# A graph layer's X1T evicted in two halves, its scale and bias columns computed on GpSimd

### What does this kernel compute?

```python
h = relu(layernorm(x))
x = x + ((1 + eps) * h + segment_sum(h[src], dst)) @ W + b            # first layer
h = relu(layernorm(x))
msg = relu(cat(h[dst], h[src], edge_attr, u[0]) @ W1.T + b1)          # second layer
x = x + relu(cat(h, segment_sum(msg, dst), u[0]) @ W2.T + b2)
```

### What does the change do?

X1T is evicted in two halves of 512 columns, each when its half of z is made, and TensorE waits for the halves in turn. VectorE keeps the reciprocal (RS); GpSimd computes RX and NMR from it, NMR by way of a new tile NM, the mean times `less_scale` (the negative of `self_scale`'s factor). GpSimd's first loop now has `coefs(i)` for i = -2 to 49, with the gathers of tile i + 5 behind it. VectorE takes a tile's own statistics ahead of the one-hots.

```diff
                 nc.vector.memset(self_scale[:, 14:22], 1.0)
+                nc.vector.tensor_tensor(less_scale[:, 0:8], eps1[:, 0:1].broadcast_to([P, 8]),
+                                        eps1[:, 1:2].broadcast_to([P, 8]), ALU.min)
+                nc.vector.memset(less_scale[:, 8:22], -1.0)
                 nc.vector.tensor_scalar(eps1[:, 3:4], eps1[:, 2:3], -1.0, None, ALU.add).then_inc(eps_link, 1)
...
                     if 0 <= t < NB:
-                        sp.wait_ge(x1t_ready, t + 1)
+                        sp.wait_ge(x1t_ready, 2 * t + 2)
                         sp.dma_start(x1t_dram[:, columns(t)], X1T[:, t % S_SLOTS, :]).then_inc(x1t_stored[t % S_SLOTS], 16)
...
             def fast_pool(pool):
-                for t in range(NB):
+                def fetch_x(t):
                     pool.wait_ge(pair_in[t % PAIR_SLOTS], 64 * (t // PAIR_SLOTS + 1))
...
                                             ALU.subtract).then_inc(rel_ready, 1)
+
+                def coefs(i):
+                    q = i % 2
+                    lo, hi = stat_range(i)
+                    if i + 2 < NB:
+                        pool.wait_ge(stat_x, i + 3)
+                    if i >= 1:
+                        pool.wait_ge(stat_x1, i)
+                    nc.gpsimd.tensor_tensor(NM[:, q, lo:hi], ST[:, q, lo:hi, 1], less_scale[:, lo:hi], ALU.mult)                      .then_inc(nm_made, 1)
+                    pool.wait_ge(rs_made, i + 3)
+                    pool.wait_ge(nm_made, i + 3)
+                    nc.gpsimd.tensor_tensor(RX[:, q, lo:hi], RS[:, q, lo:hi], self_scale[:, lo:hi], ALU.mult)                      .then_inc(rx_made, 1)
+                    nc.gpsimd.tensor_tensor(NMR[:, q, lo:hi], RS[:, q, lo:hi], NM[:, q, lo:hi], ALU.mult)                      .then_inc(nmr_made, 1)
+
+                for t in range(G_SLOTS):
+                    fetch_x(t)
+                for i in range(-2, NB + 1):
+                    coefs(i)
+                    if i + 2 + G_SLOTS < NB:
+                        fetch_x(i + 2 + G_SLOTS)
 
...
 
-                def coefs(i):
-                    q = i % 2
+                def inverse(i):
                     lo, hi = stat_range(i)
                     dve.wait_ge(sd_made, i + 3)
-                    nc.vector.reciprocal(RS[:, q, lo:hi], SD[:, q, lo:hi]).then_inc(rs_made, 1)
-                    dve.wait_ge(rs_made, i + 3)
-                    nc.vector.tensor_tensor(RX[:, q, lo:hi], RS[:, q, lo:hi], self_scale[:, lo:hi], ALU.mult)\
-                      .then_inc(rx_made, 1)
-                    dve.wait_ge(rx_made, i + 3)
-                    nc.vector.scalar_tensor_tensor(out=NMR[:, q, lo:hi], in0=ST[:, q, lo:hi, 1], scalar=-1.0,
-                                                   in1=RX[:, q, lo:hi], op0=ALU.mult, op1=ALU.mult).then_inc(nmr_made, 1)
+                    if i >= 0:
+                        dve.wait_ge(nmr_made, i + 1)
+                    nc.vector.reciprocal(RS[:, i % 2, lo:hi], SD[:, i % 2, lo:hi]).then_inc(rs_made, 1)
 
...
                 for i in range(-2, NB + 1):
+                    if i + 2 < NB:
+                        stats_own(i + 2)
                     if 0 <= i + 1 < NB:
                         onehots(i + 1)
                     if 0 <= i - 1 < NB:
                         stats_x1(i - 1)
-                    if i + 2 < NB:
-                        stats_own(i + 2)
                     if 0 <= i < NB:
...
                         fetched_h(i + 2)
-                    coefs(i)
+                    inverse(i)
 
...
                     if 0 <= i < NB:
-                        act.wait_ge(z_made, i + 1)
                         if i >= S_SLOTS:
                             act.wait_ge(x1t_stored[i % S_SLOTS], 16 * (i // S_SLOTS))
-                        nc.scalar.activation(X1T[:, i % S_SLOTS, :], ps[1][:, :], ACT.Identity,
-                                             bias=K[:, C_B0:C_B0 + 1]).then_inc(x1t_ready, 1)
+                        for half in range(2):
+                            act.wait_ge(z_made if half else z_left, i + 1)
+                            at = slice(half * HALF, (half + 1) * HALF)
+                            nc.scalar.activation(X1T[:, i % S_SLOTS, at], ps[1][:, at], ACT.Identity,
+                                                 bias=K[:, C_B0:C_B0 + 1]).then_inc(x1t_ready, 1)
 
...
                     if t >= 0:
-                        pe.wait_ge(x1t_ready, t + 1)
                         if t >= 2:
                             pe.wait_ge(h1_ready, t - 1)
                         for j in range(CHUNKS):
+                            if j % 4 == 0:
+                                pe.wait_ge(x1t_ready, 2 * t + 1 + j // 4)
                             last = nc.tensor.matmul(ps[2 + t % 2][:, j * P:(j + 1) * P],
...
                             at = slice(half * HALF, (half + 1) * HALF)
-                            last = nc.tensor.matmul(ps[1][:, at], w0s[:, :], RT[:, at], start=False, stop=True,
-                                                    skip_group_check=True)
-                        last.then_inc(z_made, 1)
+                            nc.tensor.matmul(ps[1][:, at], w0s[:, :], RT[:, at], start=False, stop=True,
+                                             skip_group_check=True).then_inc(z_made if half else z_left, 1)
 
                 pe.wait_ge(rt_left, NB)
                 pe.wait_ge(rt_right, NB)
-                pe.wait_ge(x1t_ready, NB)
+                pe.wait_ge(x1t_ready, 2 * NB)
                 pe.wait_ge(h1_ready, NB)
```

More of the change, by code:

```diff
@@ L86, in gnn_kernel @@
         self_scale = sb("self_scale", [P, STATS])
+        less_scale = sb("less_scale", [P, STATS])
         eps_ln = sb("eps_ln", [P, 1])
@@ L276, in gnn_kernel @@
             RX = fsb("RX", [P, 2, STATS])
+            NM = fsb("NM", [P, 2, STATS])
             NMR = fsb("NMR", [P, 2, STATS])
@@ L303, in gnn_kernel @@
             rx_made = sem("rx_made")
+            nm_made = sem("nm_made")
             nmr_made = sem("nmr_made")
@@ L310, in gnn_kernel @@
             rt_right = sem("rt_right")
+            z_left = sem("z_left")
             z_made = sem("z_made")
```

### What does the profiler show before the change?

The page is one execution under the profiler, slowest core; times in us unless marked ns, Lnnn a source line. Parts: engine busy times, 40 slices in busy tenths (PEclk is TensorE's granted clock), DMA queues, the critical chain, the costliest instruction groups (busy, mean ns, idle before and its releaser), DMA issues.

```text
span 1043.5 us, 16835 instructions
## 1 busy us (share of the span) xinstructions
PE 939.8 (90%) x4865; PEld 657.4 (63%) x4865; DVE 552.5 (53%) x1654; ACT 631.3 (60%) x1377; POOL 702.9 (67%) x743
## 2 busy tenths in 40 slices
PE   0399999999999999749999999999999999999997
PEld 0266666666666666527666766666666766667664
DVE  3599999999999999412222232223222322223221
ACT  0289999999999999814444443444444444444443
POOL 1677666666666667557777777777777777777710
PEclk9999999999999999959999999999999999999999
DMA  2569988888888887675777777777777777777752
GB/s 69 120 193 238 264 233 238 243 245 239 235 247 238 242 234 250 190 202 141 216 222 243 205 211 220 239 209 212 214 242 217 210 211 234 225 204 208 214 183 101
DMA packets 259630, 221.83 MB, mean 213 GB/s; under 512 B 66109, under 2 KB 229377, under 8 KB 259538
## 3 DMA queue, kind: packets, MB, share of 16 engines
q1 hardware_dynamic: 237170, 175.14, 57.2%
q0 software_dynamic: 22144, 45.40, 15.9%
q10 hardware_dynamic: 224, 0.20, 0.1%
HBM read 143.59 MB, written 77.07 MB: 211 GB/s over the span
## 4 chain that ended last, share of the span: by engine, by line
POOL 38%; PE 37%; issue 12%; ACT 7%; DMA 3%; DVE 0%; SPq 0%; POOLq 0%; ACTq 0%
POOL YG L454 21%; POOL YS L446 15%; PE ps L691 10%; PE ps L704 9%; ACT X1T L635 5%; PE pw L683 5%; PE ps L699 4%; PE ps L695 2%; POOL XG L437 2%; DMA YG<-h_scratch,pair_windows 2%; PE ps L745 2%; PE pw L763 1%; PE ps L740 1%; ACT H L610 1%; PE pw L782 1%
## 5 line engine op out<-in xcount | busy, mean ns | idle before, releaser
L437 POOL DMA_INDIRECT XG<-in_x_dram,pair_windows x245 | 244.3, 997 | 131.7 <-issue 61.8
L454 POOL DMA_INDIRECT YG<-h_scratch,pair_windows x245 | 252.9, 1032 | 87.5 <-issue 73.5
L446 POOL DMA_INDIRECT YS<-h_scratch,pair_windows x196 | 188.8, 963 | 62.5 <-issue 59.3
L579 DVE TENSOR_TENSOR XR<-ZR,XR 128x1024 f32<-128x1024 f32 x49 | 60.1, 1226 | 283.1 <-DMA XR<-x1t_scratch 253.2
L598 ACT ACTIVATE H<-XD,NMR,RX 128x128 f32<-128x128 f32 x392 | 164.0, 522 | 3.2 <-DVE NMR L505 1.8
L645 ACT ACTIVATE ZR<-ps,c_cols 128x1024 f32<-128x1024 f32 x49 | 54.6, 1114 | 166.5 <-PE ps L750 166.5
L610 ACT ACTIVATE H<-pw,NMR,RX 128x128 f32<-128x128 f32 x392 | 142.0, 473 | 1.1 <-DVE NMR L505 1.1
L691 PE MATMUL ps<-OH,HE 128*128 128x368 f32 (+1 forms) x392 | 126.1, 465 | 0.0
L745 PE MATMUL ps<-OH,M 128*128 128x368 f32 (+1 forms) x392 | 124.0, 459 | 0.0
L745 PEld LDWEIGHTS ps<-OH,M 128*128 128x128 f32 x392 | 74.5, 190 | 55.9 <-issue 23.4
L561 DVE TENSOR_SCALAR OHT<-DB,consts_sb 128x64 f32<-128x64 f32 x98 | 22.0, 282 | 158.2 <-DMA DB<-in_dst_dram 153.4
(11 more groups left out here) (93 smaller groups left out, 1571.6 us busy)
## 6 DMA issues: line engine op xcount, KB each, us to landing
XD<-in_x_dram SPq DMA_DIRECT2D x49, 512.0 KB, 4.4
x1t_scratch<-X1T SPq DMA_DIRECT2D x49, 512.0 KB
h_scratch<-H SPq DMA_DIRECT2D x49, 512.0 KB
YD<-h_scratch SPq DMA_DIRECT2D x49, 512.0 KB, 6.0
XR<-x1t_scratch SPq DMA_DIRECT2D x49, 512.0 KB
out_dram<-XR SPq DMA_DIRECT2D x49, 512.0 KB, 6.9
EA<-in_eaT_dram SPq DMA_DIRECT2D x98, 160.0 KB
XG<-in_x_dram,pair_windows POOLq DMA_INDIRECT x245
```

The source lines that it names most:

```text
L437: nc.gpsimd.indirect_dma_start(out=XG[:, t % G_SLOTS, c, :], out_offset=None, in_=x, in_offset=bass.IndirectOffsetOnAxis(ap=PW[:, t, c, 0: ...
L446: nc.gpsimd.indirect_dma_start(out=YS[:, t % D_SLOTS, c, :], out_offset=None, in_=h1_dram[0:min(t + 2, NB) * SUPER, :], in_offset=bass.Ind ...
L454: nc.gpsimd.indirect_dma_start(out=YG[:, t % E_SLOTS, c, :], out_offset=None, in_=h1_dram, in_offset=bass.IndirectOffsetOnAxis(ap=PW[:, t, ...
```

### How fast was the old version?

| what | us |
|---|---|
| time, median of 3 runs (range) | 1044.28 (1042.03 to 1048.71) |
| the profiled execution: its own time; its span | 1045.55; 1043.5 |
| busy in the span: PE / DVE / ACT / POOL | 939.8 / 552.5 / 631.3 / 702.9 |
| busy in 100 to 400 us (first layer), of 300.00: PE / DVE / ACT / POOL | 286.37 / 294.26 / 287.42 / 199.11 |
| busy in 450 to 1000 us (second layer), of 550.00: PE / DVE / ACT / POOL | 524.87 / 149.34 / 238.00 / 416.49 |
| granted TensorE clock in 100 to 400 us | 1.00 of full speed |

### What was expected?

It took GpSimd's program order to bound the kernel, with YS gathers behind the last columns delaying the second layer: 1044.3 + 24.9 - 7 = 1062 us, range 1050 to 1074, with chance 0.85 for slower by over 1%.

### Did it help?

New time over old: 1.0215, so slower.

| | us |
|---|---|
| time after, median of 4 runs (range) | 1066.58 (1064.45 to 1069.37) |
| time before, median of 4 runs (range) | 1044.75 (1042.03 to 1048.71) |
| ratio, 95% interval | 1.0215 (1.0195 to 1.0235) |
| the profiled execution after: its own time; its span | 1069.37; 1067.3 |
| busy in 100 to 400 us, of 300.00: PE / DVE / ACT / POOL | 289.23 / 292.01 / 300.00 / 228.53 |

The kernel is slower by 2.15%, 21.8 us by the medians. The profiled execution after is the slowest of its four, 2.8 us above their median, so times read from it may run a little high.

A forecast was written before the change was run, and what follows sets the result against it.

The forecast's parts named there:

- The delay of the first YG: Between the layers: 24 YS gathers behind GpSimd's last columns take 30.4 us, so the first YG issues 24.9 us later.
- The delay reaches the end: Second layer: it can't start without YG and waits on GpSimd's gathers through most of it, so 24.9 us reach the end.
- The first layer: Steady rounds of the first layer: an estimated 0.15 us gained a round, 7 us in all.
- The wait for the full eviction of X1T: TensorE's first-layer round: halves remove its only wait, 0.33 us for ScalarE's eviction, worth at most 16 us.
- the new limit at 7.8 us: GpSimd's first-layer round: three added operations take about 1.2 us of its 1.46 us left, making it about 7.8 us.
- The strongest way to the other side: First layer: GpSimd keeps up, the whole 0.33 us a round returns, 17 us or more, 1052 us; within 1%: 0.13.

### Why was the prediction right, and what its sum left out?

**The main cause.** The kernel is 2.15% slower, 21.8 us, because computing the columns on GpSimd puts 24 gathers of YS for the second layer behind GpSimd's last columns of the first. Before, they ran under the last four rounds of the first layer. Now they run almost alone from 438.32 us, and the second layer's first gather of YG, which TensorE needs to get beyond the first few matmuls of that layer, goes at 468.66 us in place of 447.58. This is shown from both sides. The kernel before with only a wait that holds those gathers back until the last columns took 1066.91 us, 22.9 us more than the kernel before beside it. The kernel after with only those gathers moved into GpSimd's last rounds took 1045.4 us, the time of the kernel before (ratio 1.0003, 0.9987 to 1.0019). The Trainium skill's PSUM — Partial Sum Buffer, section Engine vs sequencer instructions, calls GpSimd's queue strict FIFO; by that rule the trace agrees, as GpSimd sat idle up to 5.8 us at a time with the gathers, whose data had long been stored, next in line.

**The delay of the first YG, forecast as 24.9 us.** Right in kind and nearly in size. The gathers took 30.0 us (30.4 forecast) and started 0.37 us after the last bias columns (NMR). The forecast counted the delay from a first layer of the old length and booked that layer's gain apart. Counted in the same way, from the first layer's last z product, the first YG came 37.04 us behind it in place of 13.16, which is 23.9 us later; against the clock it came 21.1 us late, as the last z was 2.8 us early.

**The delay reaches the end.** Right. From the first YG to the last eviction (ZR) the second layer takes 590.2 us before and 592.9 us after, and between 587.5 and 593.3 us in all eight kernels timed here. The 2.7 us more are within that scatter, and the profiled execution after was the slowest of its four. TensorE's granted clock was 0.50 of full speed (1.2 GHz) around the wait in both kernels and back at 1.00 from 470 us on before and from 490 us on after, so it moved with the same shift.

**The first layer, forecast as 0.15 us gained a round, 7 us in all.** This is the step that failed, in two terms that partly cancel. The wait for the full eviction of X1T did go, as forecast, but the round was mis-sized: it fell by 0.31 us, from 7.98 to 7.67 us, which over 42 rounds is 12.95 us. The forecast had GpSimd as the new limit at 7.8 us. Its three operations and their gaps take 0.9 us from the start of NM at 218.63 us to the end of NMR at 219.52, and 0.25 us of that is a wait for the reciprocal. So GpSimd's own work fills 7.4 us of the 7.67, and it keeps up, with little to spare: ScalarE's H1 pass starts at 219.61 us, 0.09 us after NMR is made. The chain on the profile's page runs over GpSimd's gathers of XG here (17% of the span), but GpSimd waited for the reciprocal 32 times in the 300 us (39 rounds), while the trace shows no wait of ScalarE there. What bounds the round is ScalarE, busy for 300.00 of 300 us, with each operation right behind the last. And the start was left out altogether: in program order the first columns stand behind the gathers of three tiles, 9.2 us later than VectorE made them (49.33 against 40.16 us), which made the seventh tile 10.15 us late. With one tile of gathers less in front of them the first columns came 6.0 us earlier and the kernel took 1059.19 us, 7.4 us below the kernel after. Net, the last z came only 2.8 us early in place of 7, and this 4.2 us is most of the 4.6 us by which the predicted 1062 us fell short of 1066.58. That the sum came so near is in part luck, as the gain it underrated and the late start it left out have opposite signs.

**The strongest way to the other side.** The prediction's rival to itself was a gain of the whole 0.33 us a round, which would bring back 17 us or more and end at 1052 us. The rounds did give 0.31 us, but the late start took 10 of the 13 us back.

**What each part is worth.** With the halves alone on the kernel before, the kernel took 1036.65 us (ratio 0.9916, 0.9892 to 0.9940): the wait for the eviction is gone and a round is 7.79 us, which VectorE's own work fills, and H1 waits for columns that VectorE makes in turn. With the columns on GpSimd alone, X1T evicted whole, a round stays at 7.98 us and the kernel takes 1079.89 us. Together they reach 7.67 us. So the halves alone make the kernel faster by 0.84%, and moving the columns adds 0.12 us a round on top of them, about 5 us in 42 rounds, for some 10 us at the start and 24 us between the last z and the first YG. VectorE's new order, a tile's own statistics ahead of the one-hots, went with the columns in each of these kernels and was not run alone, so its share of the 0.12 us is not known. With the gathers of YS in the last rounds and one tile of gathers less ahead of the first columns, the kernel took 1041.33 us (ratio 0.9973, 0.9957 to 0.9989), still 4.7 us above the halves alone. No run combined the halves with another way to shorten VectorE's columns.

### What carries over to other kernels?

An engine that issues transfers by its own instructions has a program order, and an operation put into its loop moves more than itself: what stood behind the loop now starts when the loop's last operation is done (24 us here), and what stood before the loop now delays the first (10 us here). Look for both ends of the stage, not only for room in a steady round.

Where two limits of a round lie within a few tenths of a microsecond of each other, the gain of removing the first is the distance to the second. How long before its use an operand is ready does not give that distance: in the kernel before, NMR was made at 221.62 us and H1 started at 222.10, 0.48 us later, and yet with the 0.33 us wait gone the columns bounded the round after 0.19 us. Two lines of that kernel show it:

```profile
221.44 0.18 DVE L505 SCALAR_TENSOR_TENSOR NMR<-ST,RX 128x22 f32<-128x22 f32 x1
222.10 2.90 ACT L610 ACTIVATE H<-pw,NMR,RX 128x128 f32<-128x128 f32 x8
```

The distance was in the second engine's own round: VectorE needs 7.79 us for its work without a wait, against the 7.98 us of the round.

### What did the runs show of the hardware?

A small two-input multiplication of 128x22 float32 took 0.22 to 0.24 us on GpSimd, and 0.18 us on VectorE in the kernel with the halves alone. At this size the engines are close. The Trainium skill's GPSIMD Engine Reference, section Performance versus the Vector engine, gives a factor of 1.96 for an addition of 2048 elements a partition, a size that no run here has.

ScalarE's busy time rose from 287.42 to 300.00 us of 300. That is the wait of 0.33 us a round that is gone (12.6 us in these 300), and not more work: counted per round it was busy for 7.64 us before and 7.67 us after. Its timeline of a round after:

```profile
216.20 0.74 ACT L642 COPY RT<-ps 128x512 f32<-128x512 f32 x1
216.67 1.81 ACT L620 ACTIVATE H<-XD,NMR,RX 128x128 f32<-128x128 f32 x4
218.22 0.48 ACT L651 ACTIVATE SD<-ST,eps_ln 128x22 f32<-128x22 f32 x1
218.43 1.41 ACT L659 ACTIVATE X1T<-ps,consts_sb 128x512 f32<-128x512 f32 x2
219.61 3.02 ACT L632 ACTIVATE H<-pw,NMR,RX 128x128 f32<-128x128 f32 x8
```

The copy of RT took 0.74 us here, 0.62 us before and 0.60 us with the halves alone, where ScalarE was busy for 299.63 of 300 us too; yet the next operation starts 0.46 to 0.47 us after its start in all three. So the durations overlap, and they can lengthen with nothing lost; what lengthens them is not shown. What a round costs is read from start to start.
